# One attention and expert block on one core: weights fused in f32, two-row maxima, sums scaled on ScalarE, reordered queues, experts' input products in f16 halves

## The chip, the cores and the metric

The kernel runs on one core of a Trainium2 chip. Its engines are TensorE (PE in the profile; PEld is its loading of weights), VectorE (DVE), ScalarE (ACT), GpSimd (POOL) and SyncE (SP), which here only issues transfers. Each engine works off a queue of its own, strictly in order; engines wait for one another through semaphores. The metric is the device time of one execution in microseconds. It was 181.94 us in the median of three runs (180.2 to 182.37).

## The reference

The input is x, 4 sequences of 1024 tokens with 128 features. With xn = layernorm(x), the output is x + attention(xn) + experts(xn).

```python
qkv = mix_precision_matmul(xn, weight_qkv)   # features 0..31 and 96..127 rounded to f16, the others f32
q, k, v = jnp.split(qkv, 3, axis=-1)
s = jax.nn.softmax(jnp.einsum('bqd,bkd->bqk', q / jnp.sqrt(d), k), axis=-1)
attention = jnp.matmul(jnp.einsum('bqk,bkd->bqd', s, v), out_w.T) + out_b

top_vals, top_ids = jax.lax.top_k(x_flat @ router_w.T + router_b, 2)
top_probs = jax.nn.softmax(top_vals, axis=-1)
for e in range(8):                           # up to 256 tokens each, from the first in order
    a, b = xin @ W[e], xin @ V[e]            # 128 -> 256
    y = a * (b * jax.nn.sigmoid(b)) @ W_out[e]
    out = out.at[tok].add(y * w)
```

## The kernel before, in words

The 4096 tokens are 32 tiles of 128 rows, in 8 groups g of 4 tiles; a sequence is two groups. Everything lies in SBUF from the start to the end. Values that have to be more exact than f16 are kept as two f16 halves, HI (rounded) and LO (the rest), and a product of two such values is three products: HI by HI, HI by LO, LO by HI. In the reference only the middle band of 64 features is exact, so the LO parts are masked to that band (`mid`, `fused_mid`, `ident_mid`).

Attention is folded: the query and key weights are multiplied into one matrix and the value and output weights into another (`turn_weights`, `fuse_weights`, `fused`), so that keys are the transposed xn itself. On TensorE the work goes by units, which its queue names one by one: T turns a group's xn (tile `xT`), R makes its router scores, Q its queries, V its values; `max_scores(g, t)` multiplies the HI halves alone, from which VectorE takes each row's maximum (`max_of`, `neg_max`); `max_columns` splits the four maxima in two f16 columns of `max_cols`, and `masked_query` brings them into two rows of the masked query `qq`, which the two rows of ones in the LO half of `xT` (`one_rows`) subtract from the scores. `scores(g, k)` is the score of key block k of 8 for the group's 512 queries, in three banks of PSUM by turns (`psS`). ScalarE takes the exponential (`exps`): twice in groups 2 to 7, once rounded to f16 and once in f32, from which VectorE or GpSimd make the LO half (`low_of`; GpSimd for the key blocks in `POOL_KB`). `weigh_values(g, s)` multiplies the exponentials by the values into one bank, `psO`; a column of ones gives the sum of the row. In groups 0 and 1 it does so in f32. `scale_out` then divides by that sum.

The router's choice goes through counting units C and L to lists of rows. GpSimd gathers the rows of each expert (`gather`, 16 indirect transfers), X turns them for two experts, A and B are the two input products, Y the output product, and `scatter` adds the results to a copy of x in memory; a scatter waits until those of the expert before have landed. At the end these sums are read back over `x_sb` and joined with attention's result (`add_sums` on GpSimd for groups 0 to 6, in `scale_out` for group 7).

The order on each engine is written out by hand as a list of calls. `UNITS` is the order in which the units that use the two banks of `psM` follow one another; a unit waits until the second one before it has been read.

Of the kernel before, what the change touches and what calls it, by code (L numbers as in the profile page):

```python
# [12 lines left out]
P = 128  # L13
# [25 lines left out]
POOL_KB = (0, 3, 6)  # L39

DVE_NORM = (0,)
POOL_NORM = tuple(g for g in range(8) if g not in DVE_NORM)


def dve_has(n):
    return n // KB not in F32_ROUNDS and n % KB not in POOL_KB


def pool_has(n):
    return n // KB not in F32_ROUNDS and n % KB in POOL_KB  # L50
# [7 lines left out]
def pool_lows(n):  # L58
    return sum(1 for k in range(n) if pool_has(k))


def block_kernel(nc, x, w_qkv, out_wT, out_b, router_wT, router_b, w_in, v_in, w_out, out):
# [27 lines left out]
    with ExitStack() as ctx:  # L90
# [31 lines left out]
        w_hl, wT = (early[:, c * D:(c + 3) * D].bitcast(F16).rearrange("p (s c) -> p s c", s=2) for c in (4, 7))  # L122
        qkv_up, owT_up = early[:, 10 * D:13 * D], early[:, 13 * D:14 * D]
# [5 lines left out]
        xgT = sb("xgT", [P, 2, 2, CAP])  # L129
# [6 lines left out]
        owT = sb("owT", [P, 2, D], F16)  # L136
        rw_in = sb("rw_in", [P, E])
        rw_up = sb("rw_up", [P, E])
# [7 lines left out]
        ident_mid = sb("ident_mid", [P, P], F16)  # L146
# [14 lines left out]
        neg_mean = sb("neg_mean", [P, NT])  # L161

# [27 lines left out]
        max_cols = sb("max_cols", [P, G, P], F16)  # L190
# [5 lines left out]
        stat_s, var_s, rstd_s = sem("stat"), sem("var"), sem("rstd")  # L196
        neg_mean_s, xn_dve, xn_pool = sem("neg_mean"), sem("xn_dve"), sem("xn_pool")
# [47 lines left out]
        def sum_bank(t):  # L245
            return psX[:, 1, :] if t in (NT - 3, NT - 1) else psO[:]
# [172 lines left out]
        def _(dve):  # L419
# [75 lines left out]
            def max_columns(g):  # L495
                dve.wait_ge(max_s, G * (g + 1))
                if g > 0:
                    dve.wait_ge(qq_ps, g)
# [626 lines left out]
```

## Time and profile before

| | |
|---|---|
| median of three runs | 181.94 us (180.2 to 182.37) |
| the profiled execution's own time | 182.15 us |
| its span in the profile | 180.4 us |
| TensorE busy | 158.0 us, 88% |
| VectorE busy | 130.2 us, 72% |
| GpSimd busy | 106.3 us, 59% |
| ScalarE busy | 95.1 us, 53% |

The time of an execution is its span and what lies around it. Times in the profile count from the span's start. Matmuls overlap one another, so the time that one shows is longer than its share of a row of them; the chain of waits shows rows of them as they follow one another.

### The profile page before, as it was taken

The numbers are of one execution on the slowest core, as the hardware profiler recorded it, in microseconds if no ns is written. First come the engines' busy times: TensorE is split into PE (matmuls) and PEld (weight loads), VectorE is DVE, ScalarE is ACT, GpSimd is POOL, SyncE is SP. The second block draws the span as 40 slices with busy tenths as digits, with TensorE's granted clock in tenths as the row PEclk, the third lists the DMA queues.
The fourth block names the chain that finished last, engine by engine and source line by source line (L and its number), as shares of the span: only waits on it lengthen the run. The fifth ranks groups of instructions, "written<-read, shape, count | busy, mean of one in ns | idle before, by whom it ended". The sixth has DMA issues, their size and how long they took to land.

```text
span 180.4 us, 3884 instructions
## 1 busy us (share of the span) xinstructions
PE 158.0 (88%) x1426; PEld 114.9 (64%) x1426; DVE 130.2 (72%) x341; ACT 95.1 (53%) x184; POOL 106.3 (59%) x156
## 2 busy tenths in 40 slices
PE   0064684999999999999999999999999998999984
PEld 0042323555467978767889877776787676767783
DVE  7994769749999578849586679956982878744532
ACT  2132322235855636493495482688825748768700
POOL 7799998211031036783546388789815557459930
PEclk9999999579999999999999999999999999999999
DMA  5999944970004000220301131223111231299551
GB/s 152 255 319 343 295 110 116 349 260 5 4 0 29 5 2 15 54 57 1 29 4 15 15 33 31 49 49 29 15 20 8 21 33 16 33 293 273 164 145 44
DMA packets 27234, 16.63 MB, mean 92 GB/s; under 512 B 5536, under 2 KB 26400, under 8 KB 27168
## 3 DMA queue, kind: packets, MB, share of 16 engines
q1 hardware_dynamic: 23680, 13.90, 27.4%
q0 software_dynamic: 2816, 2.16, 9.3%
q10 hardware_dynamic: 720, 0.34, 0.9%
q8 instruction: 11, 0.18, 0.4%
q14 instruction: 7, 0.06, 0.1%
HBM read 11.02 MB, written 7.60 MB: 103 GB/s over the span
## 4 chain that ended last, share of the span: by engine, by line
PE 81%; DVE 6%; POOL 4%; issue 3%; DMA 2%; ACT 1%; ACTq 1%; POOLq 0%
PE psS L817 25%; PE psO L817 25%; PE psM L817 18%; PE psX L817 11%; DMA rw_in<-in_router_wT 2%; POOL rstd L717 2%; PE psM L851 2%; DVE neg_max L492 1%; DVE max_cols L499 1%; PE psM L919 1%; DVE stats L431 1%; POOL xn L725 1%; POOL pp L677 0%; DVE xT L463 0%; DVE pp L507 0%
## 5 line engine op out<-in xcount | busy, mean ns | idle before, releaser
L492 DVE TENSOR_REDUCE neg_max<-psX 128x1 f32<-128x1024 f32 x30 | 36.5, 1217 | 6.2 <-PE psX L817 6.1
L331 ACT ACTIVATE pp<-psS 128x512 f16<-128x512 f32 x48 | 28.9, 601 | 19.6 <-PE psS L817 14.6
L817 PE MATMUL psS<-qT,xT 128*128 128x512 f16 x128 | 39.2, 389 | 0.0
L754 POOL TENSOR_TENSOR pp<-pf,pp 128x512 f16<-128x512 f32 x18 | 23.5, 1315 | 21.3 <-ACT pf L336 21.3
L788 POOL DMA_INDIRECT x_experts<-y_sb,to_row x16 | 25.0, 1565 | 17.7 <-ACT y_sb L375 9.6
L817 PE MATMUL psO<-vp,pp 128*128 128x129 f16 x528 | 33.7, 219 | 0.9 <-DVE xn L523 0.9
L817 PEld LDWEIGHTS psO<-vp,pp 128*128 128x128 f16 x528 | 31.6, 97 | 4.6 <-issue 1.1
L507 DVE TENSOR_TENSOR pp<-psS,pp 128x512 f16<-128x512 f32 x30 | 20.4, 686 | 9.4 <-ACT psS L338 9.3
L817 PE MATMUL psS<-qq,xT 128*128 128x512 f16 x64 | 24.8, 387 | 0.0
L777 POOL DMA_INDIRECT xg<-xn_gates,from_row x16 | 16.6, 1040 | 5.4 <-issue 4.4
L851 PE MATMUL psM<-ident,xn 128*128 128x128 f32 x32 | 6.9, 354 | 14.2 <-DVE xn L441 9.4
L817 PE MATMUL psX<-xT,qT 128*128 128x512 f16 x60 | 19.2, 404 | 0.1
L817 PEld LDWEIGHTS psS<-qT,xT 128*128 128x128 f16 x128 | 12.0, 99 | 11.3 <-issue 0.8
L338 ACT ACTIVATE psS<-psS 128x512 f32<-128x512 f32 x30 | 18.2, 605 | 0.0
L514 DVE RECIPROCAL inv_sum<-psO 128x1 f32<-128x1 f32 x30 | 5.0, 166 | 16.0 <-PE psO L817 15.9
L817 PEld LDWEIGHTS psO<-v,pp 128*128 128x128 f32 x128 | 15.3, 191 | 0.9 <-DVE xn L523 0.2
L817 PE MATMUL psO<-v,pp 128*128 128x129 f32 x128 | 15.8, 276 | 0.0
L817 PE MATMUL psM<-xgT,wv 128*128 128x256 f32 x64 | 15.7, 381 | 0.0
L851 PEld LDWEIGHTS psM<-ident,xn 128*128 128x128 f32 x32 | 4.7, 181 | 16.9 <-DVE xn L441 9.4
L329 ACT ACTIVATE pp<-psS 128x512 f32<-128x512 f32 x16 | 9.4, 597 | 10.3 <-PE psS L817 10.0
L817 PEld LDWEIGHTS psM<-xgT,wv 128*128 128x128 f32 x64 | 11.9, 190 | 2.6 <-issue 0.4
L725 POOL TENSOR_SCALAR xn<-x_sb,neg_mean,rstd 128x128 f32<-128x128 f32 x28 | 12.1, 450 | 0.0
(160 smaller groups left out, 258.4 us busy)
## 6 DMA issues: line engine op xcount, KB each, us to landing
x_sb<-in_x SPq DMA_DIRECT2D x8, 256.0 KB, 6.7
xn_gates<-xn SPq DMA_DIRECT2D x4, 512.0 KB, 5.5
x_sb<-x_experts SPq DMA_DIRECT2D x8, 256.0 KB, 4.9
out<-xn SPq DMA_DIRECT2D x7, 256.0 KB, 2.5
wv<-in_w_in SPq DMA_DIRECT2D x1, 1024.0 KB, 7.5
wv<-in_v_in SPq DMA_DIRECT2D x1, 1024.0 KB, 9.7
xg<-xn_gates,from_row POOLq DMA_INDIRECT x16, 2.6
x_experts<-y_sb,to_row POOLq DMA_INDIRECT x16, 3.3
```

What stands on the lines that cost most here:

```text
L329: act.activation(pp32[:, g % 2, k, :], s, ACT.Exp, scale=1.0 / S_SCALE).then_inc(exp_f32, 1)
L331: act.activation(pp[:, g % 2, HI, k, :], s, ACT.Exp, scale=1.0 / S_SCALE)
L338: act.activation(s, s, ACT.Exp, scale=1.0 / S_SCALE).then_inc(exp_f32, 1)
L492: dve.tensor_reduce(neg_max[:, g % 2, t:t + 1], max_banks(g, t).rearrange("p a c -> p (a c)"), AX, ALU.max, negate=True).then_inc(max_s, 1)
L507: dve.tensor_tensor(pp[:, g % 2, LO, k, :], psS[:, n % 3, :], pp[:, g % 2, HI, k, :], ALU.subtract).then_inc(low_dve, 1)
L514: dve.reciprocal(inv_sum[:, t % 2:t % 2 + 1], sums[:, D:D + 1]).then_inc(inv_s, 1)
L725: ins = pool.tensor_scalar(xn[:, t, :], x_sb[:, t, :], neg_mean[:, t:t + 1], rstd[:, t:t + 1], ALU.add, ALU.mult)
L754: pool.tensor_tensor(pp[:, g % 2, LO, k, :], pf[:, u % 3, :], pp[:, g % 2, HI, k, :], ALU.subtract).then_inc(low_pool, 1)
L777: pool.indirect_dma_start(xg[:, k, :], None, xg_dram[:, :], bass.IndirectOffsetOnAxis(ap=from_row[:, k:k + 1], axis=0), bounds_check=N - 1 ...
L788: pool.indirect_dma_start(sum_dram[:, :], bass.IndirectOffsetOnAxis(ap=to_row[:, k:k + 1], axis=0), y_sb[:, k, :], None, bounds_check=N + ...
L817: return pe.matmul(o, a, b, start=first, stop=last)
L851: ins = pe.transpose(bank[:, t * P:(t + 1) * P], xn[:, g * G + t, :], ident[:])
```

## The change

It has five parts.

Weights: the weights stay f32 until they are fused. ScalarE rounds the two outer bands to f16 and back (GpSimd one of them), TensorE turns and multiplies them in f32, and the two fused matrices get banks, copies and semaphores of their own. GpSimd's steps on weights before go. The inverse root of the variance is made by ScalarE's root and VectorE's reciprocal for groups 0 and 1, with a load of the exponential's table after it, and half-groups are normalised on VectorE, ScalarE and GpSimd.

Maxima: `masked_query` goes. ScalarE masks the query itself (`query_band`), TensorE brings the columns into two rows only (`max_rows`), and ScalarE copies these two.

Sums: VectorE makes the reciprocal (`inverse_sum`), ScalarE scales (`scale_out`); group 7 stays on VectorE (`finish`).

Experts: ScalarE makes the f16 half of each expert's weights times 64, over the tiles of `x_sb` that have been normalised, and the scaled weights in place; GpSimd subtracts. The gathered rows get two halves too (`rows_turned`, `rows_low`). An input product is then three f16 products.

Order: all lists are written anew, and GpSimd makes one LO half more, in group 2.

```diff
 UNITS = [
-    ("T", 0), ("T", 1), ("T", 2), ("T", 3), ("T", 4), ("T", 5), ("T", 6), ("T", 7), ("R", 0), ("R", 1),
...
+    ("F", 0), ("T", 0), ("T", 1), ("R", 0), ("R", 1), ("T", 2), ("T", 3), ("R", 2), ("R", 3), ("T", 4),
...
-POOL_KB = (0, 3, 6)
...
+POOL_KB = ((0, 3, 6), (0, 3, 6), (0, 2, 4, 6), (0, 3, 6), (0, 3, 6), (0, 3, 6), (0, 3, 6), (0, 3, 6))
+
+DVE_NORM = ((0, 0), (1, 0))
+ACT_NORM = ((0, 1), (1, 1))
+POOL_NORM = tuple((g, h) for g in range(8) for h in range(2) if (g, h) not in DVE_NORM + ACT_NORM)
...
+        w_hl = x_sb[:].rearrange("p n d -> p (n d)").bitcast(F16).rearrange("p (e s c) -> p e s c", e=E, s=2)
+        xgT = sb("xgT", [P, 2, 2, 2 * CAP], F16)
...
-            act.preload_act_table(ACT.Exp)
+            act.preload_act_table(ACT.Sqrt)
...
-            def masked_query(g):
-                act.wait_ge(qq_ps, g + 1)
-                act.activation(qq[:, g % 2, :], psX[:, 0, :], ACT.Copy).then_inc(qq_s, 1)
+            def query_band(g):
+                act.wait_ge(q_hi, g + 1)
+                if g >= 2:
+                    act.wait_ge(s_ps, (g - 1) * KB)
+                act.activation(qq[:, g % 2, :], qT[:, HI, cols(g)], ACT.Copy, scale=mid[:, 0:1]).then_inc(qq_mid, 1)
+
+            def max_rows(g):
+                act.wait_ge(rows_ps, g + 1)
+                act.wait_ge(qq_mid, g + 1)
+                act.activation(qq[0:2, g % 2, :], psX[0:2, 0, :], ACT.Copy).then_inc(qq_s, 1)
...
+            def expert_weights_high(e):
+                act.wait_ge(w_in_s, 32)
+                for h in range(2):
+                    normalised(act, e, h)
+                act.activation(w_hl[:, e, HI, :], wv[:, e, :], ACT.Copy, scale=W_SCALE).then_inc(w_hi, 1)
+                act.activation(wv[:, e, :], wv[:, e, :], ACT.Copy, scale=W_SCALE).then_inc(w_up, 1)
...
+            def normalise(g, h):
+                act.wait_ge(rstd_dve, stat_piece(g) + 1)
+                act.wait_ge(shift_s, stat_piece(g) + 1)
+                for t in half(g, h):
+                    ins = act.activation(xn[:, t, :], x_sb[:, t, :], ACT.Identity, bias=shift[:, t:t + 1],
+                                         scale=rstd[:, t:t + 1])
+                ins.then_inc(xn_act, 1)
+
+            def scale_out(g, s):
+                t = g * G + s
+                act.wait_ge(inv_s, t + 1)
+                if s == 0:
+                    act.wait_ge(xg_out[g // 2], 16)
+                act.activation(attn[:, t, :], sum_bank(t)[:, 0:D], ACT.Copy, scale=inv_sum[:, t % 2:t % 2 + 1]
+                               ).then_inc(o_act, 1)
...
+            def inverse_of(u):
+                n = stat_tiles(u)
+                dve.wait_ge(std_s, u + 1)
+                dve.reciprocal(rstd[:, n], std[:, n]).then_inc(rstd_dve, 1)
...
+            def inverse_sum(g, s):
                 t = g * G + s
                 dve.wait_ge(pv_ps, t + 1)
-                sums = sum_bank(t)
-                dve.reciprocal(inv_sum[:, t % 2:t % 2 + 1], sums[:, D:D + 1]).then_inc(inv_s, 1)
+                dve.reciprocal(inv_sum[:, t % 2:t % 2 + 1], sum_bank(t)[:, D:D + 1]).then_inc(inv_s, 1)
...
+            def rows_low(p):
+                dve.wait_ge(xgT_hi, p + 1)
+                dve.tensor_tensor(xgT[:, p % 2, LO, :], psM[:, BANK["X", p], :], xgT[:, p % 2, HI, :],
+                                  ALU.subtract).then_inc(xgT_lo, 1)
...
-            def weights_up():
-                pool.wait_ge(qkv_s, 16)
-                pool.tensor_scalar(qkv_up, qkv_in, W_SCALE, 0.0, ALU.mult, ALU.add).then_inc(small_up, 1)
...
+            def expert_weights_low(e):
+                pool.wait_ge(w_hi, e + 1)
+                pool.wait_ge(w_up, e + 1)
+                pool.tensor_tensor(w_hl[:, e, LO, :], wv[:, e, :], w_hl[:, e, HI, :], ALU.subtract).then_inc(w_lo, 1)
...
             def branch(e, bank, off):
+                x_hi, x_lo = (xgT[:, e // 2 % 2, h, e % 2 * CAP:(e % 2 + 1) * CAP] for h in (HI, LO))
                 for c in range(HB):
-                    ins = mm(bank[:, c * CAP:(c + 1) * CAP], wv[:, e, off + c * P:off + (c + 1) * P],
-                             xgT[:, e // 2 % 2, e % 2, :], True, True)
+                    o = bank[:, c * CAP:(c + 1) * CAP]
+                    wh, wl = (w_hl[:, e, h, off + c * P:off + (c + 1) * P] for h in (HI, LO))
+                    mm(o, wh, x_hi, True, False)
+                    mm(o, wh, x_lo, False, False)
+                    ins = mm(o, wl, x_hi, False, True)
                 return ins
...
-            def masked_query(g):
+            def max_rows(g):
                 pe.wait_ge(max_lo, g + 1)
-                pe.wait_ge(consts, 2)
-                mm(psX[:, 0, :], ident_mid[:], qT[:, HI, cols(g)], True, False)
                 for t in range(G):
-                    ins = mm(psX[:, 0, t * P:(t + 1) * P], max_cols[:, t, :], ident16[:], False, t == G - 1)
-                ins.then_inc(qq_ps, 1)
+                    ins = mm(psX[0:2, 0, t * P:(t + 1) * P], max_cols[:, t, :], ident16[:], True, True)
+                ins.then_inc(rows_ps, 1)
...
+                for w in range(3):
+                    ins = pe.transpose(psS[:, 2, w * D:(w + 1) * D], qkv_in[:, w * D:(w + 1) * D], ident[:])
```

The rows below are one engine's instructions in order: the line of the code, the operation, the tile that it writes and those that it reads, and the shape.

ScalarE around the first scores, before: the last four groups are turned (`xT`), the first masked query is copied (`qq`), and the first exponentials (`pp`) follow, with a value unit (`v`) between them.

```order
L307 ACTIVATE qT<-psO 128x512
L302 ACTIVATE xT<-psM 128x512 x4
L317 ACTIVATE qq<-psX 128x512
L329 ACTIVATE pp<-psS 128x512 x4
L313 ACTIVATE v<-psM 128x4x128 x2
```

The same place now, from the last two of five pairs of weight passes on (`x_sb` holds the f16 weights here, `wv` the scaled ones).

```order
L403 ACTIVATE x_sb<-wv 128x512
L404 ACTIVATE wv<-wv 128x512
L403 ACTIVATE x_sb<-wv 128x512
L404 ACTIVATE wv<-wv 128x512
L354 ACTIVATE qq<-psX 2x512
L332 ACTIVATE xT<-psM 128x512
L337 ACTIVATE qT<-psM 128x512
L365 ACTIVATE pp<-psS 128x512
L403 ACTIVATE x_sb<-wv 128x512
L404 ACTIVATE wv<-wv 128x512
L365 ACTIVATE pp<-psS 128x512 x2
```

The copy of the two rows of maxima stands behind the weight passes, and three groups are turned later, between exponentials.

VectorE in the last rounds before: reciprocal and scaling of a sum (`inv_sum`, `xn`) stand together, with low parts of exponentials (`pp`) between.

```order
L514 RECIPROCAL inv_sum<-psO 128x1
L523 TENSOR_SCALAR xn<-psO,inv_sum 128x128
L507 TENSOR_TENSOR pp<-psS,pp 128x512
L514 RECIPROCAL inv_sum<-psO 128x1
L523 TENSOR_SCALAR xn<-psO,inv_sum 128x128
```

ScalarE in the last rounds now: two pairs of exponentials between two scalings.

```order
L442 ACTIVATE xn<-psO,inv_sum 128x128
L367 ACTIVATE pp<-psS 128x512
L372 ACTIVATE pf<-psS 128x512
L367 ACTIVATE pp<-psS 128x512
L374 ACTIVATE psS<-psS 128x512
L442 ACTIVATE xn<-psO,inv_sum 128x128
```

The scaling has moved into ScalarE's queue, behind the exponentials of the two score units that follow the sum before.

GpSimd in round 2 before: one low part, the lists of rows (six steps on 8 columns), eight gathers (`xg`), two low parts, the first scatters.

```order
L754 TENSOR_TENSOR pp<-pf,pp 128x512
L761 TENSOR_SCALAR unused<-aux 128x8
...
L777 DMA xg<-xn_gates,from_row 128x136 x8
L754 TENSOR_TENSOR pp<-pf,pp 128x512 x2
L788 DMA x_experts<-y_sb,to_row 4352x128 x2
```

The same place now.

```order
L830 TENSOR_TENSOR pp<-pf,pp 128x512
L858 DMA xg<-xn_gates,from_row 128x136 x2
L830 TENSOR_TENSOR pp<-pf,pp 128x512 x2
L858 DMA xg<-xn_gates,from_row 128x136 x6
L837 TENSOR_SCALAR unused<-aux 128x8
```

Low parts and gathers alternate, and the second half of the lists follows the first eight gathers at once.

## Rows read from the trace of the kernel before

**Rows 1.** The page's first part: busy time of each engine, share, instructions.

```profile
PE 158.0 (88%) x1426; PEld 114.9 (64%) x1426; DVE 130.2 (72%) x341; ACT 95.1 (53%) x184; POOL 106.3 (59%) x156
```

**Rows 2.** Windows, 30 to 35 us: length, busy of each engine, clock, DMA.

```profile
30.00:35.00 5.00, 3.80 (x49) 2.48 (x50) 3.90 (x10) 1.62 (x3) 1.85 (x6) 0.67 1.07 324
```

**Rows 3.** Waits of TensorE: for whom, us in total, times, longest.

```profile
PE psO L817 <- DVE xn L523: 0.9, 1, 0.9
```

**Rows 4.** Chain of waits in order of time, the head: start, us, what.

```profile
14.84 0.40 POOL owT L691
...
17.05 1.56 DVE stats L431 x8
...
19.71 1.46 PE psS L817 x3
...
34.59 1.28 PE psS L817 x3
```

**Rows 5.** The same chain: pieces of TensorE's work that give prices.

```profile
35.87 0.30 PE psM L817 x12
...
84.53 0.86 PE psM L817 x4
...
97.08 0.44 PE psX L817 x5
...
118.04 0.45 PE psM L919 x4
...
121.73 1.94 PE psS L817 x9
...
133.05 1.37 PE psO L817 x24
```

**Rows 6.** Groups of instructions by form: busy us, mean ns of one.

```profile
L492 DVE TENSOR_REDUCE neg_max<-psX 128x1 f32<-128x1024 f32 x30 | 36.5, 1217 | 6.2 <-PE psX L817 6.1
...
L754 POOL TENSOR_TENSOR pp<-pf,pp 128x512 f16<-128x512 f32 x18 | 23.5, 1315 | 21.3 <-ACT pf L336 21.3
...
L523 DVE TENSOR_SCALAR xn<-psO,inv_sum 128x128 f32<-128x128 f32 x28 | 9.8, 351 | 1.5
...
L463 DVE TENSOR_TENSOR xT<-psM,xT 128x512 f16<-128x512 f32 x8 | 5.4, 681 | 2.4 <-ACT xT L302 2.4
...
L375 ACT ACTIVATE y_sb<-psM,xg 128x128 f32<-128x128 f32 x16 | 5.0, 363 | 4.2 <-PE psM L817 4.2
...
L499 DVE TENSOR_SCALAR max_cols<-neg_max 128x4 f16<-128x4 f32 x8 | 3.0, 370 | 0.1
...
L298 ACT ACT_TABLE_LOAD x1 | 1.3, 1283 | 3.2 <-issue 3.2
...
L380 ACT ACTIVATE pp<-pp 128x384 f16<-128x384 f32 x1 | 0.5, 522 | 0.0
```

**Rows 7.** Transfers: second and third piece of x, and one of the weights.

```profile
L256 SPq DMA_DIRECT2D x_sb<-in_x x2: 508/509/510, 1.3 to 1.8; - x2
DMA to landing us min/median/max: 4.5/5.2/6.0
...
wv<-in_v_in SPq DMA_DIRECT2D x1, 1024.0 KB, 9.7
```

**Rows 8.** Timeline of VectorE: bias folds, and one step on the maxima.

```profile
20.18 0.72 DVE L458 SCALAR_TENSOR_TENSOR fused_mid<-bias_hl,ident,fused_mid 128x128 f16<-128x128 f16 x2
...
150.96 1.76 DVE L499 TENSOR_SCALAR max_cols<-neg_max 128x4 f16<-128x4 f32 x1
```

**Rows 9.** Timeline of ScalarE: one pair of exponentials.

```profile
163.15 0.61 ACT L331 ACTIVATE pp<-psS 128x512 f16<-128x512 f32 x1
163.63 0.62 ACT L338 ACTIVATE psS<-psS 128x512 f32<-128x512 f32 x1
```

**Rows 10.** Timelines of GpSimd and TensorE: the end.

```profile
172.19 1.27 POOL L795 TENSOR_TENSOR xn<-xn,x_sb 128x512 f32<-128x512 f32 x1 [0.32 <-DVE xn L523]
...
176.31 1.53 PE L817 MATMUL psX<-vp,pp 128*128 128x129 f16 x24
```

More of the change, by code:

```diff
@@ L59, in pool_lows, with f32_before @@
     return sum(1 for k in range(n) if pool_has(k))
+def f32_before(g):
+    return sum(1 for r in F32_ROUNDS if r < g)
 def block_kernel(nc, x, w_qkv, out_wT, out_b, router_wT, router_b, w_in, v_in, w_out, out):
@@ L243, in query_bank, with fused_bank, normalised, half @@
             return (psS[:, 2, :], psO[:])[g] if g < 2 else psM[:, BANK["Q", g], :]
+        def fused_bank(c):
+            return psO[:] if c == 0 else psM[:, BANK["F", 0], :]
         def sum_bank(t):
             return psX[:, 1, :] if t in (NT - 3, NT - 1) else psO[:]
+        def normalised(engine, g, h):
+            if (g, h) in DVE_NORM:
+                engine.wait_ge(xn_dve, DVE_NORM.index((g, h)) + 1)
+            elif (g, h) in ACT_NORM:
+                engine.wait_ge(xn_act, ACT_NORM.index((g, h)) + 1)
+            else:
+                engine.wait_ge(xn_pool, POOL_NORM.index((g, h)) + 1)
+        def half(g, h):
+            return range(g * G + 2 * h, g * G + 2 * h + 2)
+        def summed(engine, t):
+            if t < FUSED_G * G:
+                engine.wait_ge(o_act, t + 1)
+            else:
+                engine.wait_ge(o_dve, t + 1 - FUSED_G * G)
         def max_banks(g, t):
@@ L814, in _ @@
+            add_sums(2); add_sums(3); add_sums(4); add_sums(5); add_sums(6)
         @block.tensor
@@ L844, in turn @@
             def turn(g, bank):
-                if g in DVE_NORM:
-                    pe.wait_ge(xn_dve, DVE_NORM.index(g) + 1)
-                else:
-                    pe.wait_ge(xn_pool, POOL_NORM.index(g) + 1)
                 pe.wait_ge(consts_i, 6)
-                for t in range(G):
-                    ins = pe.transpose(bank[:, t * P:(t + 1) * P], xn[:, g * G + t, :], ident[:])
+                for h in range(2):
+                    normalised(pe, g, h)
+                    for t in half(g, h):
+                        ins = pe.transpose(bank[:, (t - g * G) * P:(t - g * G + 1) * P], xn[:, t, :], ident[:])
                 ins.then_inc(t_ps, 1)
             def router(g, bank):
-                pe.wait_ge(small_lo, 3)
+                pe.wait_ge(rw_lo, 1)
                 pe.wait_ge(xT_lo, g + 1)
@@ new lines, in _ @@
+            unit("V", 2); scores(0, 7); queries(3); max_scores(1, 2); unit("R", 4); weigh_values(0, 0)
+            unit("R", 5); max_scores(1, 3); unit("T", 6); unit("T", 7); weigh_values(0, 1); unit("R", 6)
+            unit("R", 7); max_rows(1); weigh_values(0, 2); scores(1, 0); max_scores(2, 0); unit("V", 3)
+            scores(1, 1); weigh_values(0, 3); max_scores(2, 1); scores(1, 2); scores(1, 3); scores(1, 4)
+            scores(1, 5); unit("C", 0); scores(1, 6); unit("C", 1); scores(1, 7); unit("V", 4)
@@ new lines, in _ @@
+            max_scores(2, 2); unit("V", 5); weigh_values(1, 0); max_scores(2, 3); unit("V", 6); unit("V", 7)
+            weigh_values(1, 1); max_rows(2); unit("L", 0); unit("L", 1); scores(2, 0); unit("L", 2)
+            scores(2, 1); scores(2, 2); unit("L", 3); scores(2, 3); unit("L", 4); weigh_values(1, 2)
+            unit("L", 5); scores(2, 4); scores(2, 5); unit("L", 6); unit("L", 7); max_scores(3, 0)
+            scores(2, 6); scores(2, 7); weigh_values(1, 3); queries(4); max_scores(3, 1); queries(5)
```

454 lines of the change are left out of this document (223 added, 231 removed), and 12 rows, old and new, of the table UNITS.

## The prediction

> **What bounds the kernel now.** I read the page first, for which engine leaves no room. TensorE is busy 88% of the span of 180.4 us, VectorE 72%, GpSimd 59%, ScalarE 53% [rows 1]. The window from 30 to 35 says what lies before: TensorE is busy in 3.80 of the 5 us, at a granted clock of 0.67 [rows 2]. So there are two halves: a head, in which something else comes late, and a dense part, in which every microsecond of products counts.
>
> The waits of TensorE say how little is left in the dense part: the only one there on VectorE's sums is 0.9 us, once [rows 3]. The chain of waits in order of time says what the head waits for: GpSimd's low part of the output weights at 14.84 (late because it stands behind normalising work), then VectorE's statistics, which stand in front of the band of the fused weights at 17.05, and only then the first queries at 19.71 [rows 4]. The first scores stand at 34.6 us: 1.28 us for three products, which is half speed, where the dense part takes 1.94 us for nine [rows 4, 5].
>
> **The sum is made from the first scores on.** Prices of TensorE's pieces in the dense part [rows 5]: one input product of an expert for one half of the hidden columns 0.43 us (0.86 for two, in four records); one 512-column f16 pass 0.215 (1.94 / 9); one f16 pass of 128 columns 0.057 (1.37 / 24); a masked query 0.44; four transposes 0.45; a router unit 0.30. Units of the kernel before the first scores (8 groups turned, 2 query units, 5 pairs of maxima products, 3 router units, a masked query, the fusing) are worth about 9 us at these prices. What comes after them: 64 score units of three wide passes 41.3, 27 pairs of maxima products 11.6, 7 masked queries 3.1, 24 sums of 24 f16 passes 32.9, 8 sums of 8 f32 products of 128 columns (half of 0.43 each) 13.8, 32 input products 13.8, 32 output products 6.9, 4 turnings of gathered rows 1.8, 8 value units of 12 narrow passes 5.5, 6 query units 3.9, 5 router units 1.5, the counting 1.3: 137.4. In the trace that took from 34.6 to 177.8, the end of the last sum (176.31 + 1.53 [rows 10]), so 143.2 us: 5.8 us more than the prices, which is the stretch at half clock until 40 and the few waits. I keep these 5.8 us for the changed kernel, since it too comes into its dense part after a stretch with gaps.
>
> **Experts' input products.** 32 products in f32 become 96 passes of 256 columns in f16. The trace has no f16 pass of 256 columns. Its neighbours are 128 columns at 0.057 and 512 at 0.215 [rows 5]; between them on a line by columns lies 0.110. So three passes cost 0.33 instead of 0.43: 0.10 x 32 = 3.3 us saved. The ends: at 0.057 it would be 8.3 saved, at 0.215 6.9 lost. I take the line, because a pass in this trace grows with its columns (four times the columns, 3.8 times the time).
>
> **Maxima.** The 512-column product with the masked identity goes, the four small ones stay: 0.44 becomes 0.23, for seven groups after the first scores 1.5 us saved. ScalarE pays: a masking pass and a two-row copy where there was one copy. These, the 28 scaled sums and the 16 weight passes come to some 25 us more on ScalarE, which was busy 53% [rows 1]; an f16 pair of exponentials takes 0.97 us there (two starts 0.48 apart, though each shows 0.6) [rows 9], so it does not become the bound as a sum; its order is a rival below.
>
> **The head.** I follow the chain with the old durations. The weights no longer pass through GpSimd: rounded by 5.6, turned, copied, multiplied, ready by about 8.7. Now x is late: its third piece is issued at 1.8 and lands 6.0 later, 7.8 [rows 7]. Then VectorE, in its new order: four statistics 0.8 (0.2 each [rows 4]), aggregates and the inverse root 0.8, four statistics 0.8, two tiles normalised 0.7, eight aggregates and the second inverse 1.0: 11.9. ScalarE normalises two tiles at 0.4, 12.7, and only then turns the first group, 0.6, since it is one queue; the low parts follow at 0.68 [rows 6], 14.4, and the first queries start at 14.5 instead of 19.71. They take 1.46 [rows 4], the copy 0.6, two half-speed pairs of maxima products 0.9, so VectorE's four maxima start at about 18.2. Between them stand two low parts and two small router steps: 4 x 1.22 + 2 x 0.68 + 0.4 + the columns 0.5 [rows 6] ends at 25.4 to 25.9. Here the new cover breaks: ScalarE's queue has five pairs of passes over the experts' weights in front of the two-row copy. One pass over 384 columns takes 0.52 [rows 6]; 512 columns, less the overlap of 0.12 between neighbours [rows 9], take 0.4 to 0.58, I take 0.54. They start at 22.0, after the second query's mask (the weights land at 9.08 + 9.7 = 18.8 [rows 7]), and end at 27.4; copy to 27.9. So the first scores start at about 28.4 instead of 34.6: 6.2 us gained. Left for later, against before, are three groups' transposes, one pair of maxima products, less one query unit and one router unit: 1.32 + 0.43 - 0.65 - 0.30 = 0.8 lost.
>
> By the Trainium skill (ScalarE: Activation LUTs, What ACT_TABLE_LOAD costs) each switch to another set costs 2.66 us with its drain, and the change switches from the root's set to the exponential's at about 10.3 us. By the old load alone, 1.28 [rows 6], it ends before the second inverse root comes at 11.9 and costs nothing; by that page the first queries, and the sum, would be 1 us later.
>
> **Sums on ScalarE.** VectorE loses 28 steps of 0.35 and ScalarE gains 28 of about 0.36 (the row nearest is a 128-column copy with a scale read per row) [rows 6]. On the path of TensorE this adds one hop between engines per sum. Between two sums of the last rounds stand two score units, 1.29 us; reciprocal, hop and scaling take 0.2 + 0.17 + 0.1 + 0.36. I take nothing for it, 0 to 0.3 us each as its ends.
>
> **GpSimd.** The eight low parts of weights (1.3 us each [rows 6]) lie between 24.6 and 40, where GpSimd's next dues are groups 6 and 7, needed at about 41. All gathers now follow one another, with low parts of round 2 between them: the last of these I find about 1.2 us after the sum that wants it (the scores of that key block land at 72, two gathers of 1.3 stand in front). At the end five joinings of 1.27 follow the last low part (the last of before starts at 172.19 [rows 10]), against two then: the last 256 KB leave some 0.5 us later than the last sums. Together 1.7 us lost. VectorE's fewer steps gain nothing by themselves.
>
> **Sum.** -6.2 (head) + 0.8 (deferred) - 3.3 (experts) - 1.5 (maxima) + 1.7 (GpSimd) = -8.5. The profiled execution took 182.15 us (1.75 more than its span), 0.2 above the median of 181.94. 182.15 - 8.5 = 173.65; against the median 173.4.
>
> **Rivals.**
> First, the head gives part of it back. In-order queues hold it together: if the weight passes take 0.70 instead of 0.54 (the row scaled to 512 columns without overlap), five pairs add 1.6; if the first scores then find values not ready, 2 to 3 us more. The mechanism that speaks for it: VectorE's step on the maxima's columns took 1.76 us at 150.96 beside GpSimd work, 0.37 on the mean [rows 8, 6], and now GpSimd runs its eight 1.3 us steps exactly beside four such small steps (columns, band, two bias folds), up to 1.4 each, of which some 3.5 could reach the first values. Against it: the two bias folds took 0.36 each beside GpSimd's root at 20.18 [rows 8]. The Trainium skill (SBUF — State Buffer, SBUF: two separate sides) says that the loser of the pair of ports that the two engines share fully blocks. The time would be 173.4 + 3.5 = 176.9.
>
> Second, GpSimd sets the pace of the middle: lows, gathers and scatters stand in one queue, and a scatter waits for the landing of the one before. Busy 59% before [rows 1], it gets 10.5 us of weights more and loses few; if each of rounds 2 to 5 waits 0.8 us for its last low part, +3: 176.4.
>
> Third, the other side: the hop through ScalarE. A sum that becomes ready just after a pair of exponentials began waits up to 0.97 us there [rows 9], and TensorE's one bank for sums waits with it. 28 hand-overs at 0.6 are 17 us: 190. It decides at a mean of 0.3 us: 173.4 + 28 x 0.3 = 181.8. What speaks for it: one queue, no priority. Against: 1.29 us of scores cover 0.83 us of hand-over, and two pairs and one scaling are 2.3 us against TensorE's 2.66 for two score units and one sum [rows 5, 9].
>
> Fourth, the f16 halves don't do what they are to: at 0.143 a pass they are worth nothing, 176.7; beyond that the change loses what it gained elsewhere.
>
> **Chances.** Forecast 0.50 (171 to 176), head 0.20, GpSimd 0.15, f16 passes 0.05, hop 0.05, and 0.05 for better than 171, if the clock stays up through the head's gaps (3 us less). The range from 169.5 to 178.5 leaves out the hop and the far ends, some 0.15. About 2%, 3.6 us, is what a measurement of this kernel can tell from no change; faster by more, under 178.3: 0.87; within it 0.08, slower 0.05.
>
> **What would show it.** After: first queries at 14 to 15 us, first scores at 27 to 30; expert units of six f16 records in 0.66; a masked query's place with four small products only; ScalarE busy some 120 us; no wait of TensorE for scaled sums beyond 1 us in all before the last round. Wrong it would be if TensorE shows many short waits for scaled sums, or if the granted clock is at its lower level (0.5 of full, 1.2 of 2.4 GHz) for longer than before.

## The result, and the profile after

The changed kernel took 178.74 us in the median of ten runs (177.38 to 180.05), the kernel before 181.94. The ratio is 0.9834, with a 95% interval from 0.9788 to 0.9879: faster by 1.7%, where 4.7% was predicted, and 0.24 us above the end of the range. The profiled execution took 177.73 us, 175.9 of it span; its predicted time was 173.65. It lies inside the range; the median of the ten runs is 1.0 us above it, and no trace shows what those runs spent it on.

The page's first part, after; it answers to [rows 1]:

```profile
PE 152.6 (87%) x1445; PEld 111.2 (63%) x1445; DVE 125.7 (71%) x321; ACT 119.2 (68%) x244; POOL 109.2 (62%) x150
```

TensorE has 5.4 us less to do and the span is only 4.5 shorter: the shares don't show where anything was lost. The windows do. The columns are as in [rows 2]: length, busy time of TensorE, its weight loads, VectorE, ScalarE, GpSimd, then TensorE's granted clock.

```profile
25.00:30.00 5.00, 0.78 (x5) 0.43 (x6) 4.96 (x5) 1.30 (x4) 3.93 (x4) 0.55 0.30 76
30.00:35.00 5.00, 5.00 (x28) 2.42 (x27) 3.98 (x9) 4.00 (x9) 0.72 (x1) 0.77 0.01 2
```

From 25 to 30 TensorE works 0.78 us of 5 and ScalarE 1.30, while VectorE shows itself busy all the time with five instructions. What it is busy with stands in the chain of waits, the head in order of time; it answers to [rows 4]:

```profile
13.51 1.45 PE psS L899 x3
...
21.46 2.26 DVE neg_max L590 x2
...
23.82 5.15 DVE max_cols L597
...
29.00 0.18 DVE max_cols L599
...
31.20 1.27 PE psS L899 x3
```

The first queries start at 13.51 (19.71 before, 14.5 predicted), and the last maximum is ready at 23.7, earlier than the 25 that the prediction's sum gives for it. Then one step on a tile of 128 by 4 values takes 5.15 us. The timeline of the two engines around it:

```profile
23.34 5.59 POOL L851 TENSOR_TENSOR x_sb<-wv,x_sb 128x512 f16<-128x512 f32 x5
...
23.76 5.21 DVE L597 TENSOR_SCALAR max_cols<-neg_max 128x4 f16<-128x4 f32 x1
```

GpSimd makes five low parts of the experts' weights from 23.34 to 28.93, one right behind the other. VectorE's step begins 0.4 us into the first and ends when the fifth has ended. ScalarE's weight passes, which the prediction had as the last thing late, are over by then; its timeline:

```profile
25.53 0.62 ACT L404 ACTIVATE wv<-wv 128x512 f32<-128x512 f32 x1
```

TensorE's list of waits (for whom, us in total, times, longest) charges the pair of steps on the columns with 4.9:

```profile
PE psX L899 <- DVE max_cols L599: 4.9, 2, 4.7
...
PE psO L899 <- DVE pp L605: 1.3, 1, 1.3
...
PE psO L899 <- ACT xn L442: 0.2, 1, 0.2
```

The last two of these lines are the waits for VectorE's low parts before the last round (it answers to [rows 3]) and for the sums that ScalarE now scales; the latter are 0.2 us in all.

The dense part is about as it was priced. The chain there, answering to [rows 5]:

```profile
80.65 1.37 PE psO L899 x24
...
87.35 0.66 PE psM L899 x6
88.01 0.31 PE psX L899 x4
...
91.31 1.94 PE psS L899 x9
```

One input product of an expert for both halves of the hidden columns is six records of 0.66 us in all (four of 0.86 before), so a pass of 256 columns takes 0.11, as taken from the line between 0.057 and 0.215. The two rows of maxima take 0.31, not 0.23. The sum at 80.65 is the one that was to wait 1.2 us for GpSimd's last low part of round 2; it does not wait. The end, from the chain and from GpSimd's timeline, answering to [rows 10]:

```profile
170.78 1.39 PE psX L899 x24
```

```profile
165.53 6.17 POOL L876 TENSOR_TENSOR xn<-xn,x_sb 128x512 f32<-128x512 f32 x5
```

TensorE ends at 172.17, the span 3.7 us later; before it was 2.6 (177.84 to 180.4).

### The profile page after: what moved, and what is told of

Its sections match the earlier page's. It is cut to its first block, busy times and chain, and to the rows that moved or that the text cites. A ratio compares the mean times of both kernels' runs of the same rounds, so it can differ in the third digit from the quotient of the medians.

```text
span 175.9 us, 3993 instructions
## 1 busy us (share of the span) xinstructions
PE 152.6 (87%) x1445; PEld 111.2 (63%) x1445; DVE 125.7 (71%) x321; ACT 119.2 (68%) x244; POOL 109.2 (62%) x150
## 4 chain that ended last, share of the span: by engine, by line
PE 74%; DVE 12%; ACT 5%; DMA 4%; issue 2%; SPq 1%; ACTq 0%
PE psS L899 24%; PE psO L899 23%; PE psM L899 15%; PE psX L899 10%; DVE max_cols L597 4%; DMA x_sb<-in_x 4%; DVE neg_max L590 3%; DVE xT L561 2%; ACT own L390 1%; DVE pp L605 1%; PE psM L1008 1%; SPq L288 1%; PE psM L933 1%; ACT vp L343 1%; ACT xT L332 1%
## 5 line engine op out<-in xcount | busy, mean ns | idle before, releaser
L899 PE MATMUL psS<-qT,xT 128*128 128x512 f16 x128 | 38.5, 383 | 0.5 <-ACT qq L354 0.5
L830 POOL TENSOR_TENSOR pp<-pf,pp 128x512 f16<-128x512 f32 x19 | 22.1, 1168 | 26.2 <-ACT pf L372 26.0
L605 DVE TENSOR_TENSOR pp<-psS,pp 128x512 f16<-128x512 f32 x29 | 19.8, 685 | 7.3 <-ACT psS L374 7.1
L899 PE MATMUL psS<-qq,xT 128*128 128x512 f16 x64 | 24.5, 383 | 0.0
L442 ACT ACTIVATE xn<-psO,inv_sum 128x128 f32<-128x128 f32 x28 | 10.2, 363 | 12.3 <-DVE inv_sum L611 11.8
L899 PE MATMUL psX<-xT,qT 128*128 128x512 f16 x60 | 18.3, 387 | 0.1
L374 ACT ACTIVATE psS<-psS 128x512 f32<-128x512 f32 x29 | 17.7, 610 | 0.0
L899 PE MATMUL psM<-xgT,x_sb 128*128 128x256 f16 x96 | 12.5, 273 | 0.0
L851 POOL TENSOR_TENSOR x_sb<-wv,x_sb 128x512 f16<-128x512 f32 x8 | 9.0, 1148 | 5.3 <-ACT wv L404 5.3
L372 ACT ACTIVATE pf<-psS 128x512 f32<-128x512 f32 x19 | 11.4, 599 | 0.0
L899 PEld LDWEIGHTS psS<-qq,xT 128*128 128x128 f16 x64 | 6.3, 99 | 7.7 <-issue 0.3
```

Of the source, the lines that this page charges most:

```text
L372: act.activation(pf[:, u % 3, :], s, ACT.Exp, scale=1.0 / S_SCALE).then_inc(exp_f32, 1)
L374: act.activation(s, s, ACT.Exp, scale=1.0 / S_SCALE).then_inc(exp_f32, 1)
L442: act.activation(attn[:, t, :], sum_bank(t)[:, 0:D], ACT.Copy, scale=inv_sum[:, t % 2:t % 2 + 1]).then_inc(o_act, 1)
L605: dve.tensor_tensor(pp[:, g % 2, LO, k, :], psS[:, n % 3, :], pp[:, g % 2, HI, k, :], ALU.subtract).then_inc(low_dve, 1)
L830: pool.tensor_tensor(pp[:, g % 2, LO, k, :], pf[:, u % 3, :], pp[:, g % 2, HI, k, :], ALU.subtract).then_inc(low_pool, 1)
L851: pool.tensor_tensor(w_hl[:, e, LO, :], wv[:, e, :], w_hl[:, e, HI, :], ALU.subtract).then_inc(w_lo, 1)
```

## The experiments

The theory: VectorE's small step is shut out (it has started and makes no headway) for as long as GpSimd's run of low parts lasts, and that wait is what the prediction lost in the head. The main rival: the head would have been late anyway, through ScalarE's weight passes in front of the copy of the two rows, or the clock gives the gain back. All ratios are to the kernel before, measured on the same chip.

**GpSimd starts the low parts later.**

```diff
 def expert_weights_low(e):
+    pool.wait_ge(fused_mid_s[1], 3)
     pool.wait_ge(w_hi, e + 1)
```

> GpSimd starts the low parts of the experts' weights only after VectorE's fused_mid steps on the bias; nothing else moves. Theory 1 (the lock: VectorE's 128x4 step on the maxima's columns stands still for GpSimd's whole run of low parts, and that wait is on TensorE's path): the step falls from 5.21 to 0.2 to 0.4 us, the first scores move from 31.0 to 26.5 to 27 (ScalarE's last weight pass still ends at 26.15, then the copy of the two rows, 0.6), the low parts move to about 27 to 33, where GpSimd stood idle, and the time is 178.7 - 4 = 174.5 (173.7 to 175.3). Theory 2 (the weight passes on ScalarE, or the clock, hold the head anyway, and an earlier start is given back): first scores at 28.5 or later, or earlier but with the time above 177.5.

175.6 us, ratio 0.9682 (0.9577 to 0.9788); two of the four executions took 174.6, the other two, the profiled one with them, 176.6 and 176.8. Timelines of VectorE, GpSimd and TensorE in this kernel, a window of it, and the chain at 26.8:

```profile
23.43 0.17 DVE L597 TENSOR_SCALAR max_cols<-neg_max 128x4 f16<-128x4 f32 x1
...
28.60 6.73 POOL L852 TENSOR_TENSOR x_sb<-wv,x_sb 128x512 f16<-128x512 f32 x6 [5.66 <-DVE fused_mid L550]
...
41.08 2.83 DVE L597 TENSOR_SCALAR max_cols<-neg_max 128x4 f16<-128x4 f32 x1
...
41.62 2.25 POOL L852 TENSOR_TENSOR x_sb<-wv,x_sb 128x512 f16<-128x512 f32 x2
...
42.73 3.56 PE L900 MATMUL psO<-v,pp 128*128 128x129 f32 x16 [1.08 <-ACT xn L442]
```

```profile
40.00:50.00 10.00, 8.33 (x71) 6.97 (x70) 8.42 (x16) 4.17 (x10) 4.47 (x9) 0.83 0.85 264
```

```profile
26.82 0.82 PE psS L900 x3
```

The step fell from 5.21 to 0.17 and the first scores came 4.4 us earlier, as the theory has it. Half of the executions have the 4 us that were expected; the profiled one gives 2 back: the low parts now end at 35.3, GpSimd's normalising of groups 6 and 7 stands behind them, ScalarE's last weight passes wait for that and a scaled sum stands behind these. TensorE waits 1.08 for the sum and comes back at the lower clock: 16 f32 products take 3.56, where they take 1.98 a little later. VectorE is shut out once more here, for 2.83 at 41.08: two small fills of GpSimd (41.09 to 41.64) and two low parts stand without a gap until 43.87. TensorE shows no wait for that step. Another 0.9 is a wait in the last round for sums that are read back. I had written that the low parts fall where GpSimd stood idle; it stood idle there because VectorE's statistics came late with the rest, and with those in time the low parts are in the way.

**The step in another form.**

```diff
-dve.tensor_scalar(max_cols[:, :, 0], neg_max[:, g % 2, :], 1.0 / ONE_ROW, None, ALU.mult).then_inc(max_hi, 1)
+dve.tensor_scalar(max_cols[:, :, 0], neg_max[:, g % 2, :], 1.0 / ONE_ROW, None, ALU.mult, ALU.add,
+                  accum_out=max_sum[:, 0:1]).then_inc(max_hi, 1)
```

> The first step on the maxima's columns also writes its sum into one column, which makes it another form of the same operation; GpSimd's run of low parts stays beside it. If only the form without the sum is shut out (theory 1a): both steps on the columns 0.2 to 0.3 us, first scores at 26.5 to 27, the next step of the old form (fused_mid, 128x128) takes the wait instead, up to 3.5 us, off the path; time 174.5 to 175.5. If every VectorE step with two inputs in SBUF is shut out as well (theory 1b): the first step 0.2, the second (neg_max and max_cols as inputs) about 5, time unchanged at 178.7 within 0.7. If any VectorE step that reads SBUF is shut out (1c): the first step stays at 5.2, time unchanged. Theory 2 has no change of the time in any case.

177.82 us, 0.9823 (0.969 to 0.9957): no change that shows. VectorE's timeline:

```profile
23.41 0.16 DVE L598 TENSOR_SCALAR_CACHE_REDUCE max_cols<-neg_max 128x4 f16<-128x4 f32 x1
...
23.61 4.90 DVE L601 SCALAR_TENSOR_TENSOR max_cols<-neg_max,max_cols 128x4 f16<-128x4 f32 x1
```

In the form that also writes its sum the first step runs through beside GpSimd, in 0.16. The second step, with two inputs from SBUF, takes over the whole wait. So it is theory 1b: the plain scaling and the step with two inputs are shut out, the scaling that also writes its sum is not; that a step reads SBUF is not enough.

**GpSimd waits for itself between the low parts.**

```diff
 def expert_weights_low(e):
+    if e > 0:
+        pool.wait_ge(w_lo, e)
     pool.wait_ge(w_hi, e + 1)
```

> GpSimd waits for its own low part before to be finished before it starts the next one; order and place unchanged. If VectorE is shut out because GpSimd's instructions stand one behind the other without a gap (theory 1, the run is what holds): the step on the columns takes at most 1.3 us, first scores at 26.9 to 27.5, and the low parts are a little further apart, 1.2 to 1.4 instead of 1.12; time 174.5 to 175.5. If GpSimd wins whenever both want it, gap or not: 5 us again, first scores at 31 to 31.5, time 178.7 to 179.3.

173.94 us, 0.962 (0.953 to 0.9711). Timelines and windows:

```profile
23.31 6.10 POOL L853 TENSOR_TENSOR x_sb<-wv,x_sb 128x512 f16<-128x512 f32 x5
...
23.75 0.74 DVE L597 TENSOR_SCALAR max_cols<-neg_max 128x4 f16<-128x4 f32 x1
...
25.30 0.62 ACT L404 ACTIVATE wv<-wv 128x512 f32<-128x512 f32 x1
...
25.90 1.09 DVE L542 TENSOR_SCALAR fused_mid<-fused,mid 128x128 f16<-128x128 f16 x1
...
26.54 1.01 PE L901 MATMUL psS<-qT,xT 128*128 128x512 f16 x2
...
27.52 2.04 DVE L550 SCALAR_TENSOR_TENSOR fused_mid<-bias_hl,ident,fused_mid 128x128 f16<-128x128 f16 x2
```

```profile
25.00:30.00 5.00, 4.99 (x20) 1.72 (x18) 4.96 (x7) 4.33 (x9) 4.36 (x5) 0.66 0.30 74
30.00:35.00 5.00, 5.00 (x49) 3.38 (x47) 4.72 (x20) 4.27 (x9) 2.27 (x3) 1.00 0.00 0
```

The place, the order and the work are unchanged; there is only a gap between GpSimd's instructions. The step takes 0.74, which is the rest of the low part that was running. Each later step of VectorE on SBUF (1.09, and 2.04 for two, where they take 0.24 and 0.73 in the changed kernel with GpSimd idle) waits for the low part that runs then and no longer. The five low parts take 6.10 instead of 5.59. These waits give 4.8 us, more than expected. The rival falls as what lost them: ScalarE's passes end at 25.9 and the first scores start at 26.54. What the passes still hold is at most the 0.9 us to the 25.63 of a version without them, below. The time is 0.5 above the 173.4 of the prediction, but that is partly luck: in this profiled execution the head is 1.9 better than forecast (26.54 for 28.4), the stretch from there to TensorE's end 1.0 longer (141.4 for 140.4), and the end 0.6 longer.

**One wait in the run, before the fourth low part.**

```diff
+    if e == 3:
+        pool.wait_ge(w_lo, e)
```

> The changed kernel with one single wait in GpSimd's run: before the fourth low part it waits for its own third. If VectorE is shut out to the end of a run without a gap: the step on the columns ends when the third low part ends, at about 26.8, so it takes 3.0 us (against 5.2 with five in a row and 0.7 with waits before each), first scores at about 28.6 to 28.9, time 173.9 + 2.2 = 176.1. If a run doesn't matter and the wait before e = 1 was what helped: 5.2 and 178.7, or 0.7 and 173.9.

176.63 us, 0.973 (0.9649 to 0.981). VectorE's and TensorE's timelines:

```profile
23.76 2.91 DVE L597 TENSOR_SCALAR max_cols<-neg_max 128x4 f16<-128x4 f32 x1
...
28.70 1.06 PE L901 MATMUL psS<-qT,xT 128*128 128x512 f16 x2
```

Five in a row 5.21, three in a row 2.91, one at a time 0.74; the time goes with it, 178.74, 176.63, 173.94. It is the length of the run without a gap that is waited for.

**The experts' products in f32 again,** all else as changed: no weight passes, no low parts of weights and of gathered rows.

```diff
...
-    mm(o, wh, x_hi, True, False)
-    mm(o, wh, x_lo, False, False)
-    ins = mm(o, wl, x_hi, False, True)
+    ins = mm(bank[:, c * CAP:(c + 1) * CAP], wv[:, e, off + c * P:off + (c + 1) * P],
+             xgT[:, e // 2 % 2, e % 2, :], True, True)
...
```

> The changed kernel with the experts' input products in f32 as before: no weight passes on ScalarE, no low parts on GpSimd, no low part of the gathered rows; the order of everything else is the changed kernel's. Theory 1: with the low parts the block goes too: the step on the columns 0.2 to 0.4, first scores at 25.0 (nothing of ScalarE's in front of the copy), 6 us earlier; the 64 f32 products of 256 columns cost 32 x 0.10 = 3.2 us more; ScalarE and GpSimd have 8 to 9 us less each. Time 178.7 - 6.0 + 3.2 = 175.9 (174.8 to 177). Theory 2 (the head's gain is given back by the clock or by later waits): 180 or above. If the f16 products gain nothing: 178.7 - 6 = 172.7.

175.46 us, 0.9679 (0.9557 to 0.9801). From the chain, the head and the end, and TensorE's timeline:

```profile
25.63 1.28 PE psS L892 x3
```

```profile
161.25 5.35 DMA x_sb<-x_experts
```

```profile
167.15 1.54 PE L892 MATMUL psO<-vp,pp 128*128 128x129 f16 x24 [0.19 <-DVE xn L617]
```

The block goes with the low parts: the first scores start at 25.63. From there to TensorE's end (170.08) it takes 144.45 us, against 26.54 to 167.93, 141.39, with f16 and the paced low parts. Some 0.4 of the 3.06 at most is a wait of the last round for the sums that are read back (TensorE stands idle 0.19, and the two sums of 24 products there start 1.73 apart instead of 1.37); the rest, 2.7, to all of it is what the f16 products are worth, against 3.3 by the prices. So the part that was to save 3.3 us cost 4.8 as it was first queued, and the changed kernel would have been faster without it.

**Sums back on VectorE,** from the paced version: the 28 scalings stand behind their reciprocals again.

```diff
 # VectorE, inverse_sum(g, s)
...
+    dve.wait_ge(inv_s, t + 1)
+    dve.tensor_scalar(attn[:, t, :], sum_bank(t)[:, 0:D], inv_sum[:, t % 2:t % 2 + 1], None, ALU.mult
...
```

> The version with paced low parts, and the 28 scaled sums back on VectorE behind their reciprocals; ScalarE loses 28 steps of 0.36. By my step on the sums (the hop to ScalarE costs nothing, and VectorE's 28 steps of 0.35 cost nothing either, since TensorE is the bound): 173.9 within 0.8. By the rival that the move unloads a VectorE that is nearly the bound: 28 sums wait some 0.2 longer, and VectorE is busy 10 us more, 176 to 179. By the rival of the hop: without it faster, 171 to 173.

173.57 us, 0.9563 (0.9483 to 0.9644), against 173.94: the same. The page:

```profile
PE 151.8 (88%) x1445; PEld 110.6 (64%) x1445; DVE 131.6 (77%) x349; ACT 110.5 (64%) x216; POOL 109.4 (64%) x150
```

VectorE is busy 77% and ScalarE 64%, instead of 72 and 70 in the paced version, and TensorE does not notice. The hop costs nothing that shows, and the relief of VectorE gives nothing.

**The two rows before the fifth pair of weight passes,** from the paced version.

```diff
-expert_weights_high(2); expert_weights_high(3); expert_weights_high(4); max_rows(0)
-turned_high(4); query_high(2); exps(0, 0); expert_weights_high(5); exps(0, 1); exps(0, 2)
+expert_weights_high(2); expert_weights_high(3); max_rows(0)
+turned_high(4); query_high(2); exps(0, 0); expert_weights_high(4); exps(0, 1)
+expert_weights_high(5); exps(0, 2)
```

> The version with paced low parts, and ScalarE copies the two rows of maxima after four pairs of weight passes instead of five; the fifth stands between the first exponentials. With the block gone, the passes are the last thing late: they end at 25.9, the rows are ready at 25.2. Theory: copy at 25.2, first scores at 25.9 instead of 26.5, time 173.9 - 0.5 = 173.4. Rival: the pair then delays the first exponentials (1.04 against 0.65 us of scores each) and the gain is given back: 173.9 or above.

174.43 us, 0.9593 (0.9497 to 0.969): no gain. In the profiled execution of this kernel the maxima themselves came 0.5 us later, and the first scores started at 26.60, so it does not tell whether the order was worth anything.

**The end of the kernel,** from the paced version: the last four tiles of the output issued from ScalarE's queue, and group 7's sums read back first.

```diff
-for g in range(NG):
+for g in (NG - 1, *range(NG - 1)):
     sp.dma_start(x_sb[:, tiles(g), :], sum_t[:, tiles(g), :]).then_inc(sum_in[g], 16)
...
 for t in range(FUSED_G * G, NT):
-    summed(sp, t)
-    sp.dma_start(out_t[:, t, :], attn[:, t, :]).then_inc(out_s, 16)
+    summed(act, t)
+    act.dma_start(out_t[:, t, :], attn[:, t, :]).then_inc(out_s, 16)
```

> The version with paced low parts, and two changes at the end: the last four tiles of the output are issued from ScalarE's queue as each is finished, not from SyncE's behind the seven group outputs, and group 7's sums are read back first. If the end is set by the outputs standing behind GpSimd's joinings in SyncE's queue (my pricing of the tail): the last tile's output is issued 0.1 after VectorE's last step instead of behind the others, the stretch from TensorE's last product to the end of the span falls from 3.7 to about 2.7 to 3.1, time 173.9 - 0.8 = 173.1. If the transfers themselves set the end: 173.9 within 0.3.

176.14 us, 0.966 (0.9571 to 0.9748): the median is 2.2 above the version without, though the two intervals overlap, and the 173.1 expected is missed. GpSimd's and TensorE's timelines, of the longest of the four executions, 177.56 (the others are at 174.67 to 176.17):

```profile
162.95 1.26 POOL L878 TENSOR_TENSOR xn<-xn,x_sb 128x512 f32<-128x512 f32 x1 [2.95 <-DMA x_sb<-x_experts]
164.17 1.15 POOL L830 TENSOR_TENSOR pp<-pf,pp 128x512 f16<-128x512 f32 x1
...
165.57 2.64 PE L901 MATMUL psO<-vp,pp 128*128 128x129 f16 x24 [3.85 <-POOL pp L830]
```

With group 7 read first, group 1 lands later, GpSimd's joining of it waits 2.95, the last low part of round 7 stands behind that joining, and TensorE waits 3.85 and comes back at the lower clock (2.64 for 24 products). That is what happened in this execution; how much of it the shorter ones have, no trace shows. Two more kernels undo the new order of reading and keep the queue, with the sums on ScalarE and on VectorE.

> The version with paced low parts, and only the last four tiles of the output on ScalarE's queue; the sums are read back in the old order. If the slow run of the version with both changes came from the new order of the read-back (the first joinings on GpSimd waited for it, and the last low part stood behind them): no wait of TensorE before the last round beyond 1.3, the stretch from TensorE's last product to the end of the span 2.8 to 2.9 instead of 3.7, time 173.9 - 0.8 = 173.1. If it came from the outputs on ScalarE's queue: 175 or above again. If the seven group outputs set the end as much: 173.9.

> The version with paced low parts and with the scaled sums back on VectorE, and the last four tiles of the output on ScalarE's queue. By the sum of the parts: 173.6 - 0.8 = 172.8 (172 to 173.6). If the end is set by GpSimd's five joinings and their outputs: 173.6.

175.55 us, 0.9631 (0.9579 to 0.9683; executions from 173.47 to 176.43), and 174.75, 0.9629 (0.9579 to 0.9679; 173.99 to 176.32): neither reaches what was expected, and neither is better than what it was made from. By its time the first fits the case of its expectation in which the outputs on ScalarE's queue cost something, but its trace does not show that. In its profiled execution, of 176.43, TensorE's wait before the last round is back at 1.2, with another of 0.7 for the sums read back, and the first scores start at 28.42 instead of 26.54, before anything that the edit touches: the third piece of x took 7.58 us to land, 6.57 in the changed kernel, and the first queries start at 14.51, in the paced version at 13.52. Its TensorE ends at 171.14 and its span at 174.7, 3.6 later. So whether that queue costs anything is open. In the second, TensorE ends at 169.60 and the span at 173.2, 3.6 us later, as in the paced version (167.93 and 171.6). So the end is not set by the last tiles' place in SyncE's queue, and what these expectations priced at 0.8 is worth nothing. The second's median is 1.2 above that of the version it was made from, with intervals that overlap. Right behind its first scores (26.86) the windows show the lower clock throughout the first one and into the next:

```profile
25.00:30.00 5.00, 4.91 (x15) 1.93 (x16) 4.96 (x9) 3.88 (x8) 4.52 (x4) 0.50 0.37 96
30.00:35.00 5.00, 5.00 (x34) 2.78 (x33) 3.83 (x18) 3.95 (x8) 2.11 (x3) 0.91 0.00 0
```

The version it was made from has 1.00 in both. Nothing in the edit touches the head, but VectorE's step took longer in this execution; its timeline and GpSimd's:

```profile
23.43 1.40 DVE L593 TENSOR_SCALAR max_cols<-neg_max 128x4 f16<-128x4 f32 x1
```

```profile
22.82 0.86 POOL L803 TENSOR_SCALAR xn<-x_sb,neg_mean,rstd 128x128 f32<-128x128 f32 x2
23.66 6.09 POOL L855 TENSOR_TENSOR x_sb<-wv,x_sb 128x512 f16<-128x512 f32 x5
```

The step began beside GpSimd's last normalising step, which ends at 23.68, and got through only behind the first low part, since no gap lies between those two: 1.40, where it took 0.76 in the version this was made from. TensorE stood idle for 0.9 behind it. So the normalising step seems to count in a run as a low part does.

## Why the prediction was wrong

By its own steps, on the profiled execution: predicted 173.65, measured 177.73, so 4.1 lost.

The step that failed is in the head: between the last maximum and the copy of the two rows it has "the columns 0.5", out of the mean of 0.37 in [rows 6]. They took 5.4 (5.21 + 0.17). That mean is itself seven steps of some 0.17 and the one of 1.76: it gave neither what the step takes nor what it can take. The steps ahead of it were better in sum than written: queries at 13.51 for 14.5, although the third piece of x landed at 8.9 for 7.8, the last maximum over a microsecond earlier, ScalarE's last pass ending at 26.15 for 27.4. By the chain, as for the 34.6 of before, the scores start at 26.54 without the block, as the paced version shows, not at 28.4; with it at 31.20. Against the forecast that is 2.8 lost, and 4.7 against what the change would give.

The mechanism was in the prediction, as the first rival, with the right engines, the right step, and the right row: 1.76 at 150.96 [rows 8]. Its price was wrong. "Up to 1.4 each" takes one GpSimd instruction as the longest wait, which is what that row shows, since one low part alone was running there, by GpSimd's timeline before:

```profile
150.95 1.73 POOL L754 TENSOR_TENSOR pp<-pf,pp 128x512 f16<-128x512 f32 x1
```

Here five stood in a row, and the wait is the rest of that row: 2.91 with three, 5.21 with five. And the price was spread over "the first values", while it fell on the first scores, since the maxima were ready 0.4 us after the run began. Rightly priced, the rival alone still does not give the 178.74. In the prediction's own sum the columns would end at 30.3 instead of 25.4, but the weight passes were to hold the scores until 28.4 anyway; with the 2.0 us that lie between the columns' end and the first scores in this trace (29.2 to 31.2) the scores would start at 32.3, 3.9 later, so the time would be 177.3. What lies above that comes from the other terms below, and from the 1.0 us by which the median exceeds the profiled execution; the steps ahead of the columns, better than written, take 1.1 off again (31.2 for 32.3).

What spoke against it, the two bias folds at 0.36 each beside GpSimd's root [rows 8], is no counterexample: the same two folds took 2.04 beside paced low parts. So it depends on GpSimd's operation: beside its root these steps went through, beside its low parts they waited. What in a GpSimd instruction decides that was not tried.

The Trainium skill (SBUF — State Buffer, SBUF: two separate sides) says that the pair of ports is held for the whole instruction by whoever starts first, and that a VectorE operation with two SBUF inputs takes part as well. The second half agrees with the trace: 4.90 for the step with two inputs. The first half is too short here: 5.21 us across five instructions, and only a gap between them lets VectorE in.

The other terms. The experts' products: the price of a pass was right, 0.66 per six; as a whole they are worth 2.7 to 3.1, not 3.3. The maxima: 0.31 instead of 0.23 for the two rows, so 0.9 saved, not 1.5. Sums: nothing, as predicted, and the third rival (17 us) is refuted by 0.2 us of waits and by the run with the sums on VectorE. GpSimd's pace, the second rival, is not seen: no wait for a low part in the middle, and the 1.2 at the end of round 2 did not come. Instead small stalls stand in the dense part: the step on the maxima's columns again, 1.06 of the chain at 117.48 beside a low part of exponentials (TensorE stood idle for 0.26 of it), and 1.3 before the last round. From the first scores to the end of TensorE's last product it took 141.0, predicted 140.4 (143.2 + 0.8 - 3.3 - 1.5 + 1.2). The end: 3.7 after TensorE instead of the 3.1 predicted (2.6 + 0.5). Head 2.8, dense part 0.6, end 0.6: 4.0 of the 4.1. What sets the end is open.

The exponential's table, loaded in the middle of the head, took 1.28 and delayed nothing that the chain of the changed kernel shows. In the paced version it stands in the chain (1.20 at 9.99), but what ScalarE's next step needs was ready only 0.15 before that step started. The Trainium skill (ScalarE: Activation LUTs, What ACT_TABLE_LOAD costs) gives 2.66 for a switch with its drain; here the load alone, as in [rows 6], is what the rows show.

With the block TensorE was longer at its lower clock. It was busy 0.05, 0.12 and 0.54 us of the three from 22 to 25 and stood still from 24.5 to 29.2. Its granted clock was 1.00 (2.4 GHz) from 20 to 25 and 0.50 (1.2 GHz) from 26 to 32, so the first score unit took 1.27 at the lower level. Before, it was 0.50 from 32 to 38, as long, so the prediction's sign of a longer stay did not come. The paced version has 1.00 instead of 0.77 in the window from 30 to 35, but 0.66 from 25 to 30, so the clock fell there too, without such a stand. In the profiled executions of the two versions with the rows first and with the sums on VectorE the windows from 25 to 35 show 1.00 throughout, and these executions took 173.42 and 173.39, against 173.35 of the paced version: a higher clock from 25 to 30 alone, while the head still waits, gave nothing that these executions show.

Better than both kernels: the changed kernel with a wait of GpSimd before each low part but the first, 173.94 us, or the same with the sums on VectorE, 173.57. What is left open: a version of the second step on the columns that does not have two inputs in SBUF was not tried, nor was which further GpSimd operations shut VectorE out.

## What to carry to other kernels

When work is moved to GpSimd, look not at how long one of its instructions is but at how many stand in its queue without a wait between them, and at which VectorE steps with two SBUF inputs (or a plain scaling of a tile) fall beside that run: a step of 0.2 us can take the length of the whole run. A row in which such a step was long once is the price for one instruction; multiply it by the run, and then ask how much of that something else covers: here the step took 5.2 us, and the first scores came 4.7 later for it. Where a run can't be moved, a wait of GpSimd for its own last instruction cost 0.13 us each here (6.10 against 5.59 for five) and let the other engine in.

## What the runs showed of the hardware

- VectorE shut out across a run: 0.74, 2.91 and 5.21 us for the same 128x4 step beside one, three and five low parts of 1.12 us, against 0.17 with GpSimd idle. Other GpSimd steps count in the run: 2.83 beside two small fills and two low parts, and, as it seems, 1.40 beside the rest of a normalising step and one low part.
- The same scaling in the form that also writes its sum is not shut out beside the low parts: 0.16. The step with two inputs behind it is: 4.90. Two such steps took 0.72 beside GpSimd's root and 2.04 beside its low parts.
- An f16 pass of 256 columns takes 0.11 us, on the line between 0.057 for 128 and 0.215 for 512 columns.
- Twice TensorE came back from a wait at the lower clock: after 1.08 us, the last of several waits, 16 f32 products took 3.56 instead of 1.98; after 3.85, 24 f16 products took 2.64 instead of 1.53. After the 1.3 before the last round of the changed kernel it did not: 24 products took 1.53.
